# Moving the token sort into the routing program of an attention and mixture-of-experts kernel

### What is the reference?

```python
def _moe_forward(input_features, centroids, ln_g, ln_b, W1, b1, W2, b2):
...
    logits = x.astype(jnp.float32) @ centroids.astype(jnp.float32).T
    assign = jnp.argmax(logits, axis=-1)
    onehot = jax.nn.one_hot(assign, E, dtype=x.dtype)
    disp = jnp.einsum('te,td->etd', onehot, x)
    mu = disp.mean(-1, keepdims=True)
    var = disp.var(-1, keepdims=True)
    xn = (disp - mu) * jax.lax.rsqrt(var + LN_EPS)
    xn = xn * ln_g[:, None, :] + ln_b[:, None, :]
    h = jax.nn.relu(jnp.einsum('etd,edf->etf', xn, W1) + b1[:, None, :])
    y = jnp.einsum('etf,efd->etd', h, W2) + b2[:, None, :]
    y = disp + y
    out = jnp.einsum('te,etd->td', onehot, y)
...
x = x + _layernorm(_L0_attn_ref(_layernorm(x, axis=-1), ...), axis=-1)
x = x + _layernorm(_L0_ffn_ref(_layernorm(x, axis=-1), ...), axis=-1)
```

### Which lines change?

The sort program goes; its work is appended to the engines' streams of the attention program. VectorE makes the choice after the last logits and before the last four blocks of rows are added. The counts get a column of zeros in front (TE = NT + 1), so that the scan itself is exclusive and the subtraction behind it is left out; the index is split into tile and place with a bit mask and a subtraction. GpSimd makes the constants during the routing; VectorE works out EX while the index product runs. SyncE asks for the last two blocks of W1 before those of W2. In the experts' program GpSimd issues the first eight gathers before it clears XG; eps2 is set at the start of the kernel; VectorE waits for each of the first eight gathers by that gather's own semaphore; TensorE waits for W2 only before the first down product. The buffers of keys and values are reused for the sort.

```diff
 route_sync (SyncE), at its end:
+            for e in range(LATE, E):
+                sp.dma_start(W1s[:, :, e * F:(e + 1) * F], w1_v[e]).then_inc(w1_in, 16)
+            for e in range(SOON, E - 1):
+                load_w2(sp, W2s, w2_v, w2_in, e)
+            for k in range(RX):
+                sp.wait_ge(x1_out[k], 16 * (NQD // RX))
 route_masks (GpSimd):
-            pool.wait_ge(pj_ready, QT)
-            pool.tensor_copy(counts_q[:, :, :], ints[:, :].unsqueeze(2).broadcast_to([P, P, OBT])).then_inc(made, 1)
+            pool.wait_ge(pj_ready, 2 * QT)
+            pool.tensor_copy(counts_q, over(ints[:, :], [P, P, OBT], 2)).then_inc(made, 1)
+            pool.memset(keep, 1.0).then_inc(made, 1)
+            pool.memset(OH, 0.0).then_inc(made, 1)
+            pool.tensor_copy(iota, ints[:, 0:2 * NT]).then_inc(made, 1)
+            pool.tensor_scalar(first_slot, ints[:, 0:NT], float(P), None, ALU.mult).then_inc(made, 1)
+            pool.tensor_scalar(prio, ints[:, 0:E], -1.0, float(E), ALU.mult, ALU.add).then_inc(made, 1)
+            pool.tensor_scalar(part, intp[:, :], -1.0, float(P), ALU.mult, ALU.add).then_inc(made, 1)
+            pool.tensor_scalar(backward, ints[:, 0:NT], -1.0, float(NT - 1), ALU.mult, ALU.add).then_inc(made, 1)
+            pool.wait_ge(made, 13)
             pool.memset(keep[:, :, 0:1], 0.0).then_inc(made, 1)
+            pool.tensor_scalar(counts_a, counts_q[:, 0:NS, :], float(P), None, ALU.mult).then_inc(made, 1)
 route_vector (VectorE):
                 if t == NQD - 1:
                     logits(t)
+                    choose(dve)
                 dve.wait_ge(xr_in[t % RX], 16 * (t // RX + 1))
 sort_vector (VectorE), after the counts:
+            dve.wait_ge(counts, 1)
+            then(dve.tensor_tensor_scan(cum.rearrange("p e t -> p (e t)"), keep.rearrange("p e t -> p (e t)"),
+                                        tot.rearrange("p e t -> p (e t)"), 0.0, ALU.mult, ALU.add))
+            then(dve.tensor_tensor(full, cum[:, :, NT:TE].broadcast_to([P, E, NT]),
+                                   over(first_slot, [P, E, NT], 1), ALU.is_gt))
+            then(dve.tensor_reduce(tiles, full, AX, ALU.add))
+            dve.wait_ge(counts, 2)
+            dve.tensor_tensor(slot, cum[:, :, 0:NT], pfx, ALU.add).then_inc(rt, 1)
...
+            then(dve.tensor_copy(dest_int, dest))
+            then(dve.tensor_single_scalar(low_int, dest_int, P - 1, ALU.bitwise_and))
+            then(dve.tensor_copy(bf, low_int))
+            then(dve.tensor_tensor(af, dest, bf, ALU.subtract))
...
+            then(dve.tensor_tensor(exc, over(iota[:, 0:NS], [P, NS, E - 1], 2), over(tend[:, 0:E - 1], [P, NS, E - 1], 1),
+                                   ALU.is_ge))
+            then(dve.tensor_reduce(exf, exc, AX, ALU.add))
+            then(dve.tensor_copy(EX[:, :], exf))
+            dve.wait_ge(sl_ready, 1)
 experts, GpSimd:
-            pool.memset(XG[:, :], 0.0).then_inc(zeroed, 1)
-            pool.memset(eps2[:, :], EPS * EPS).then_inc(zeroed, 1)
-            pool.wait_ge(zeroed, 2)
...
                                         bounds_check=NTOK - 1, oob_is_err=False).then_inc(first_x[t], 16)
+            pool.memset(XG[:, :], 0.0).then_inc(zeroed, 1)
+            pool.wait_ge(zeroed, 1)
 experts, TensorE and ScalarE:
-            pe.wait_ge(w2_in, 16 * E)
...
             turn_x(1)
+            pe.wait_ge(w2_in, 16 * E)
             steps(pe, step, 1, NS - 2)
...
-            act.wait_ge(zeroed, 2)
 experts, VectorE:
-                    dve.wait_ge(x1_kept, a + 1)
+                    if isinstance(a, int) and a < RING:
+                        dve.wait_ge(first_x[a], 16)
+                    else:
+                        dve.wait_ge(x1_kept, a + 1)
```

More of the change, by code:

```diff
@@ L205, in build @@
         lg = causal[:, 0:NT * E].rearrange("p (t e) -> p t e", e=E)
-        keep = causal[:, NT * E:2 * NT * E].rearrange("p (e t) -> p e t", e=E)
         G = thirds[0:E, 0:NPAR * P]
@@ L211, in build @@
         intp = sb("intp", [P, 1], I32)
[L212 to L220, removed]
+        eps2 = sb("eps2", [P, 1])
+        attention(nc, eps, eps2, spare, xv, Wc_down, Wq_up, Wkv_up, Wc_proj, centroids, ident, identb, Y, W1s, w1_v, w1_in,
+                  W2s, w2_v, w2_in, LT, LX, Wpx, xr_in, x1_rows, causal, thirds, lg, G, (ln_g, ln_b, b1),
+                  (below, ones, ints, intp), IDX, EX, PT)
+        experts(nc, spare, b2, ident, eps, eps2, Y, W1s, w1_in, W2s, w2_in, x1_rows, LT, IDX, EX, PT, out)
 def load_w2(sp, W2s, w2_v, w2_in, e):
@@ L230, in rows_in, with attention @@
     return LT[:, k * QT * D:(k + 1) * QT * D].rearrange("p (i d) -> p i d", d=D)
-def attention(nc, eps, spare, xv, Wc_down, Wq_up, Wkv_up, Wc_proj, centroids, ident, identb, Y, W1s, w1_v, w1_in,
-              W2s, w2_v, w2_in, LT, LX, Wpx, xr_in, x1_rows, x1_out, causal, thirds, lg, G, params, par_in, masks):
-    below, ones, ints, intp, keep, counts_q, made = masks
+def attention(nc, eps, eps2, spare, xv, Wc_down, Wq_up, Wkv_up, Wc_proj, centroids, ident, identb, Y, W1s, w1_v, w1_in,
+              W2s, w2_v, w2_in, LT, LX, Wpx, xr_in, x1_rows, causal, thirds, lg, G, params, masks, IDX, EX, PT):
+    below, ones, ints, intp = masks
     with ExitStack() as ctx:
@@ L244, in attention @@
             .rearrange("p (g c h q) -> p g c h q", g=NG, c=QC, h=GH)
-        K = [sb(f"K{k}", [P, T], BF16) for k in range(2)]
-        V = [sb(f"V{k}", [P, TB, HD, 2]) for k in range(2)]
+        room_kv = sb("room_kv", [P, 4 * NQ])
+        K = [room_kv[:, k * T // 2:(k + 1) * T // 2].bitcast(BF16) for k in range(2)]
+        V = [room_kv[:, T + k * 2 * TB * HD:T + (k + 1) * 2 * TB * HD].rearrange("p (j d u) -> p j d u", j=TB, u=2)
+             for k in range(2)]
         T3 = thirds[:, 0:T].bitcast(BF16).rearrange("p (n t) -> p n t", n=2)
@@ L255, in attention @@
         MT = [sb(f"MT{c}", [3 * MS, P], BF16) for c in range(QC)]
-        junk = sb("junk", [P, 2, NQ], BF16)
+        junk = room_kv[:, 3 * NQ:4 * NQ].bitcast(BF16).rearrange("p (k q) -> p k q", k=2)
         masks_made = sem("masks_made")
@@ L435, in norm_vector @@
             dve.memset(eps[:, :], EPS).then_inc(eps_set, 1)
+            dve.memset(eps2[:, :], EPS * EPS)
             def statistics(t, k):
@@ L647, in attention, with carve, over @@
         SOON = 4
+        par_in = sem("par_in")
+        made = sem("made")
+        x1_out = [sem(f"x1_out{k}") for k in range(RX)]
+        TE = NT + 1
+        used = [0]
+        def carve(*shape):
+            size = 1
+            for k in shape:
+                size *= k
+            at = used[0]
+            used[0] += size
+            assert used[0] <= 4 * NQ
+            flat = room_kv[:, at:at + size]
+            if len(shape) == 2:
+                return flat.rearrange("p (a b) -> p a b", a=shape[0])
+            return flat
+        iota = carve(2 * NT)
+        first_slot = carve(NT)
+        prio = carve(E)
+        part = carve(1)
+        backward = carve(NT // 2).bitcast(BF16)
+        keep = carve(E, TE)
+        OH = carve(E * TE // 2).bitcast(BF16).rearrange("p (e t) -> p e t", e=E)
+        best = carve(NT)
+        tie = carve(NT, E)
+        cum = carve(E, TE)
+        slot = carve(E, NT)
+        full = carve(E, NT)
+        tiles = carve(E)
+        tend = carve(E)
+        tbeg = carve(E)
+        dest = carve(NT)
+        dest_int = carve(NT).bitcast(I32)
+        low_int = carve(NT).bitcast(I32)
+        af = carve(NT // 2).bitcast(BF16)
+        bf = carve(NT // 2).bitcast(BF16)
+        tok = carve(NS)
+        exf = carve(NS)
+        exc = R1[:, 0:NS * (E - 1)].rearrange("p (s e) -> p s e", e=E - 1)
+        NQT = NT // OBT
+        counts_q = Y[:, 0:OBT * P // 2].bitcast(BF16).rearrange("p (q t) -> p q t", t=OBT)
+        counts_a = Y[:, NQ:NQ + OBT * NS // 2].bitcast(BF16).rearrange("p (a t) -> p a t", t=OBT)
+        TQ = Y[:, 2 * NQ:2 * NQ + NT * P // 2].bitcast(BF16).rearrange("p (q t) -> p q t", t=NT)
+        TA = Y[:, 6 * NQ:6 * NQ + NT * 3 * NS // 2].bitcast(BF16).rearrange("p (k a t) -> p k a t", k=3, t=NT)
+        pfx = bank[:, 4, 0:E * NT].rearrange("p (e t) -> p e t", e=E)
+        tot = bank[:, 5, 0:E * TE].rearrange("p (e t) -> p e t", e=E)
+        slp = bank[:, 6, 0:2 * NS]
+        ptp = bank[:, 7, 0:NPAR * E]
+        par_t = sem("par_t")
+        rt = sem("rt")
+        oh_ready = sem("oh_ready")
+        counts = sem("counts")
+        eq_ready = sem("eq_ready")
+        tables_ready = sem("tables_ready")
+        sl_ready = sem("sl_ready")
+        def over(ap, shape, axis):
+            return ap.unsqueeze(axis).broadcast_to(shape)
         def half_of(t):
@@ L670, in route_sync @@
                     sp.dma_start(rows[t - 1], xv[:, (t - 1 + RX) * QT:(t + RX) * QT, :]).then_inc(xr_in[t - 1], 16)
+            for e in range(LATE, E):
[4 more added lines that the diff above has]
+                sp.wait_ge(x1_out[k], 16 * (NQD // RX))
+        MADE = 15
         def route_masks(pool):
```

(80 more changed lines are left out.)

158 lines of the change are left out of this document (removed).

### Where does the old version spend its time?

The page is one execution under the profiler, slowest core; times in us unless marked ns, Lnnn a source line. Parts: engine busy times, 40 slices in busy tenths (PEclk is TensorE's granted clock), DMA queues, the critical chain, the costliest instruction groups (busy, mean ns, idle before and its releaser), DMA issues. The chain is left out here.

```text
span 895.0 us, 20243 instructions
## 1 busy us (share of the span) xinstructions
PE 829.1 (93%) x5520; PEld 494.9 (55%) x5521; DVE 639.4 (71%) x2136; ACT 551.8 (62%) x1244; POOL 289.9 (32%) x548
## 2 busy tenths in 40 slices
PE   7999999999999999999999999349999999999993
PEld 3533343333433334333333348239999999999993
DVE  7789889888888989888988607824555555555552
ACT  3624767767776767666776866036666666666661
POOL 4502323342234232432233320142344333334211
PEclk8977999999999999999999999669999999999997
DMA  6111223212311111101141019930011100100000
GB/s 201 42 40 64 82 100 109 87 54 80 105 63 46 42 50 54 61 25 57 63 148 41 26 45 300 355 138 19 29 32 33 34 31 26 35 31 20 18 25 1
DMA packets 55764, 62.92 MB, mean 70 GB/s; under 512 B 13166, under 2 KB 47366, under 8 KB 55568
## 3 DMA queue, kind: packets, MB, share of 16 engines
q1 hardware_dynamic: 51952, 53.71, 18.2%
q0 software_dynamic: 3744, 8.40, 2.9%
HBM read 36.12 MB, written 9.57 MB: 51 GB/s over the span
## 5 line engine op out<-in xcount | busy, mean ns | idle before, releaser
L898 ACT ACTIVATE W2s<-bank 128x512 f32<-128x512 f32 (+1 forms) x512 | 257.2, 572 | 127.5 <-PE bank L811 125.2
L947 DVE CUSTOM_DVE_ANT_0 junk<-bank,causal 128x384 bf16<-128x384 f32 (+3 forms) x512 | 220.7, 485 | 32.5 <-PE bank L780 31.2
L780 PE MATMUL bank<-K,W2s 96*128 96x512 bf16 (+3 forms) x768 | 223.8, 337 | 8.2 <-DVE R L919 5.7
L811 PE MATMUL bank<-W2s,K 99*128 99x512 bf16 (+3 forms) x768 | 226.6, 332 | 4.6 <-ACT W1s L898 2.7
L950 DVE TENSOR_REDUCE MP<-bank 128x1 f32<-128x512 f32 x256 | 162.5, 680 | 14.9 <-PE bank L780 14.8
L1078 POOL TENSOR_SCALAR_AFFINE_SELECT W2s<-W2s 128x512 f32<-128x512 f32 x96 | 61.2, 637 | 297.3 <-ACT W2s L898 295.2
L1526 PE MATMUL hp<-XNT,LT 128*128 128x128 f32 x1248 | 147.2, 277 | 2.4 <-DVE XNT L1602 2.4
L1526 PEld LDWEIGHTS hp<-XNT,LT 128*128 128x128 f32 x1248 | 146.7, 193 | 5.0 <-DVE XNT L1602 3.1
L811 PEld LDWEIGHTS bank<-W2s,K 99*128 99x128 bf16 x768 | 68.3, 98 | 145.0 <-ACT W2s L898 63.8
L1534 PE MATMUL yp<-W2s,LT 128*128 x624 | 141.2, 379 | 0.7 <-DVE z L1614 0.7
L828 PE MATMUL bank<-W2s,V 128*32 128x512 f32 (+2 forms) x1152 | 128.8, 531 | 0.2 <-ACT W1s L884 0.2
(11 more groups left out here) (189 smaller groups left out, 803.5 us busy)
## 6 DMA issues: line engine op xcount, KB each, us to landing
W2s<-W2s SPq DMA_DIRECT2D x160, 64.0 KB, 2.6
W1s<-in_L_ffn_W_dram SPq DMA_DIRECT2D x8, 1024.0 KB, 5.4
W2s<-in_L_ffn_W_dram SPq DMA_DIRECT2D x8, 1024.0 KB, 9.5
Y<-in_L_attn_x_dram SPq DMA_DIRECT2D x8, 512.0 KB, 6.9
Y<-W1s SPq DMA_DIRECT2D x32, 128.0 KB
W1s<-den_rows SPq DMA_DIRECT2D x16, 256.0 KB
LT<-in_L_attn_x_dram SPq DMA_DIRECT2D x8, 512.0 KB, 7.1
x_rows<-LT SPq DMA_DIRECT2D x8, 512.0 KB, 5.0
```

What stands on the lines that cost most here:

```text
L780: last = pe.matmul(bank[:, at:at + w], Q[0:NR, g, i // BW, h, i % BW * P:(i % BW + 1) * P], K[b % 2][0:NR, k * NQ:k * NQ + w], start=True, ...
L811: last = pe.matmul(dst[:, i, :], K[b % 2][0:KR, j * P:(j + 1) * P], Q[0:KR, g, c, h, off:NQ], start=True, stop=True)
L898: act.activation(PR[t % RB][:, heads[0]:heads[-1] + 1, off:NQ], unit_of(ST[(NU * n + u) % STB], s), ACT.Exp, scale=SCALE).then_inc(exp_don ...
L947: op = dve.tensor_tensor_reduce(junk[:, done % 2, at:at + w], src, causal[:, NQ - w:NQ], 1.0, LOWEST, ALU.add, ALU.max, dst)
```

### How long did it take before?

| what | value |
|---|---|
| median of 3 runs | 900.78 us (897.99 to 903.1) |
| profiled execution, its own time | 896.76 us |
| profiled execution, its span | 895.0 us |
| TensorE busy | 829.1 us, 93% of the span |
| VectorE busy | 639.4 us, 71% |
| TensorE busy from 536 to 566 us (30 us) | 25.04 us |
| TensorE busy from 566 to 599 us (33 us) | 11.62 us |
| TensorE busy from 612 to 880 us (268 us) | 267.27 us |
| granted clock in these three stretches | 0.97, 0.51, 1.00 |
| DMA share in these three stretches | 0.95, 0.77, 0.09 |

### Did it help?

New time over old: 0.9964, so close to no change.

The changed kernel took 895.09 us (median of 20 runs, 891.45 to 897.74). The kernel before took 897.67 us (20 runs, the three known ahead of the change among them); the two medians lie 2.6 us apart. The measured ratio is 0.9964, with a 95% interval of 0.9948 to 0.998. On 897.67 us that is 3.2 us less, with 1.8 to 4.7 us as its interval; 6.2 us were forecast. The profiled execution took 893.3 us, its span is 891.6 us.

What follows compares the result with a forecast made beforehand. Bound taken: not TensorE but a serial chain of short VectorE operations, index product, program boundary and first gather before the first expert product. Terms 2.4, 0.9, 0.5 and 2.4 sum to 6.2: 900.8 - 6.2 = 894.6 us, range 890 to 899.3.

Steps and rivals of the forecast that it cites:

- the band that was given 0.27: The whole kernel's time: within 0.5% of the kernel before, chance 0.27.
- The choice of expert ahead of the last rows and no program boundary: Routing: choice starts near 563.5 us, counts run beside the rows, scan begins near 567.5 instead of 569.90; 2.4 us won.
- The shorter chain behind the scan: Behind the scan: a subtraction (0.42 us) and two or three small operations go; 0.9 us won.
- No clearing of XG and eps2 ahead of the first gather: Behind the boundary: GpSimd no longer fills XG and eps2 before the first gather, issued at 585.47; 0.5 us won.
- The wait for the first gather alone: VectorE's first statistics, at 591.51 us: waiting only for the first gather, landing near 589, wins up to 2.4 us.
- What the chain loses moves the end by the same amount: From the first expert product on, the loop runs at TensorE's pace, so the chain's whole 6.2 us reaches the end.
- The weights W1, asked for first, no longer hold up ScalarE: Experts' weights: W1 is asked for ahead of W2 and no longer holds up ScalarE; no size given.
- The strongest way to no gain: Constants on GpSimd hold VectorE and TensorE 5 to 6 us, arriving weights slow the earlier gathers: 902 us; no own chance.

### Why was the prediction right in direction and too large in size?

The forecast was 894.6 us, 6.2 us less than before, in four terms. The kernel came to 895.09 us, and against runs of the kernel before the gain is 3.2 us (1.8 to 4.7). That the two times lie 0.5 us apart is luck: the forecast started from 900.78 us, the median of three runs, and over 20 runs the kernel before took 897.67. The likeliest outcome named, faster by over 0.5% (a chance of 0.66), did not come; the measured 0.36% lies in the band that was given 0.27.

All times below are counted from VectorE's last addition of logits, which both kernels have; where a distance from another instruction is meant, it is named. The main cause of the gain is the sort's chain: the first gather of token rows is issued 18.30 us behind the last logits instead of 22.12. The main cause of the missing half is that gather's landing. Issued earlier, it meets the weights that still arrive, releases VectorE 7.1 us after its issue, where VectorE had waited 6.0 us before, and nothing is left of the term for waiting on single gathers.

- The choice of expert ahead of the last rows and no program boundary, 2.4 us forecast: the scan of the counts starts 1.82 us earlier behind the logits. The choice was priced at five passes of about 0.42 us; the fifth, which writes the one-hot in another order of axes, took 1.27 us.
- The shorter chain behind the scan, 0.9 us: 1.73 us. VectorE takes up the index product 16.26 us behind the logits instead of 19.81, and 1.82 of these 3.55 us came ahead of the scan. The multiply-add of 256 elements fell from 0.78 to 0.43 us. Before, GpSimd computed the tiles' experts in that moment (its subtraction ran from 572.91 to 573.57 us); now VectorE does that while it waits for the index product, which shortens the wait from 1.48 to 0.48 us without moving the end. In the Trainium skill the GPSIMD Engine Reference (1. Specifications) says that GpSimd's interface to SBUF is shared with VectorE and contends with VectorE instructions that read two SBUF inputs; this pair of rows agrees, though no run here took GpSimd's work alone away. The multiplication by the one-hot behind it fell from 0.70 to 0.43 us; there both GpSimd's work beside it and the order in which the one-hot is read had changed.
- No clearing of XG and eps2 ahead of the first gather, 0.5 us: 0.27 us in this pair (3.82 less 3.55); four further traces of the changed order issue the gather after 18.05 or 18.06 us, which would make it 0.52. The three terms together, 3.8 us, are what the trace shows at the first gather, but a short and a long term cancelled there.
- The wait for the first gather alone, 2.4 us: this is the step that failed. With the earlier sort but the old waits (XG cleared ahead of the gathers, VectorE waiting for a counter that GpSimd raises gather by gather), VectorE's first statistics of the gathered rows began 25.47 us behind the logits, against 25.44 with the new waits: 0.03 us. The prediction read "a gather lands after 2.7 to 3.6 us" from a row over all eight gathers and laid it on the first one at its new place. In the kernel before, the new wait alone brought the statistics from 6.04 to 4.69 us behind the gather's issue, 1.35 us, so even there it was worth less than 2.4. And the landing follows what else the DMA engines carry: with the same gather at the same place VectorE was released 3.2 us after the issue at a DMA share of 0.14 (three blocks of W2 and the bias b2 asked for behind it), 4.6 us at 0.81 (those blocks not loaded), and 7.1 us at 1.07 (the changed kernel). The Trainium skill, DMA: Bandwidth & Descriptors (Issuing engines are not separate DMA queues), says that transfers run on the same 16 DMA engines and interleave whichever engine started them; the three traces agree.
- The change also moved the weights towards the gather, which no term held. SyncE stores the last rows before it asks for the weights, and the choice ahead of those rows put the first request 5.26 us behind the logits instead of 2.59. No run here asked for the weights ahead of that store.
- What the chain loses moves the end by the same amount: not quite. The experts' first product took 6.30 us at a granted clock of 0.59 against 5.18 at 0.73 before, which turned 2.71 us into 1.6. It was not forecast at all. With 56 products of the identity run on TensorE ahead of it, it took 3.84 us at 1.00, but over six other traces 5.18 to 6.10 us, without order, so this pair's 1.1 us need not stand for the 20 runs.
- The weights W1, asked for first, no longer hold up ScalarE: right. Its copy begins at 579.81 us of the trace, right behind the boundary, and no longer waits for the DMA. It was in no term of the sum.
- The strongest way to no gain had two parts. VectorE was not held by the constants that GpSimd makes during the projections: it made them from 537.59 to 541.59 us; from the logits of the first of the eight projection steps to those of the second 3.04 us passed, against 2.98 before, and to those of the last 22.70 against 22.69. That the earlier gathers would be slowed by the weights still arriving was named there, with no price of its own, and it is what happened.

With three blocks of W2 not loaded at all, the statistics began 22.64 us behind the logits instead of 25.44 and the end came 3.58 us earlier than in the changed kernel, so the traces show the weights in flight as the cause. Timed, that kernel took 892.26 us, against 895.08 in the same set of runs for a kernel whose trace ends where the changed one's does (28 products of the identity ahead of the first tile). With these weights and b2 asked for behind the first gather the statistics came after 21.29 us, but TensorE then stood still for 4.94 us where it waits for W2, and the end came after 330.38 us, against 330.11.

One thing stays open. Behind the last logits the traces give the change 1.54 us, and 1.82 us with the old waits; the timed gain is 3.2 us, with 1.8 as the lower end of its interval. The attention ahead ends up to 10 us apart from trace to trace. Two kernels with the same sort, whose traces end 329.83 and 330.14 us behind the logits, gained less against the kernel before in their own sets of runs: 895.54 against 896.68 us with the old waits, and 895.08 against 895.87 with 28 products of the identity ahead. So the remaining microsecond did not come again and may be chance; whether part of it comes from the keys and values lying elsewhere was not tried.

### What carries over to other kernels?

When a transfer on the critical path is moved earlier, look at what the DMA engines carry at its new time, not at its landing time in the old trace. Bytes that have to arrive anyway are a second path beside the chain: here they made the earlier gather slow, and moved behind the gather they made TensorE wait. Check also whether the reordering delays their requests, as it did here by 2.7 us. And a landing row over several transfers does not price the first of them: read when its own waiter was released.

### What did the runs show of the hardware?

- A gather of 128 rows of 256 float32 released its waiter 3.2, 4.6 and 7.1 us after issue at DMA shares of 0.14, 0.81 and 1.07. Issued 4 us later, in the kernel before with single waits, it took 4.7 us at 0.73.
- Keeping TensorE busy ahead of a product shortened that product most where the work ran up to it; the end came no earlier in either run. After 7.87 us of identity products the engine worked 0.44 us in 5.30, and the granted clock over the next product was 0.71, between the levels of 0.50 (1.2 GHz) and 1.00 (2.4 GHz). With 56 such products, which ended 1.2 us ahead of it, it was 1.00. The product took 5.31 and 3.84 us.
- A VectorE write of 256 bf16 elements in transposed order took 1.27 us in the changed kernel, against 0.42 for the same comparison written in order before.
